# Feed forward: the silu two positions behind its first tap, with four buffers, and the maximum two positions later

**Profile.** One profiled execution on the slowest core, in us unless ns is written; L12 is line 12 of the kernel. 1 busy time (PEld: TensorE's weight loads), 2 busy tenths in 40 slices (PEclk: granted clock), 3 DMA queues, 4 the chain that ended last, 5 costly groups with the idle time before them and its releaser, 6 DMA issues.

```text
span 2776.8 us, 54710 instructions; the slowest of 8 cores (2752.4 to 2776.8 us)
## 1 busy us (share of the span) xinstructions
PE 2250.1 (81%) x17540; PEld 1282.5 (46%) x17540; DVE 1729.3 (62%) x3514; ACT 1615.2 (58%) x2215; POOL 632.3 (23%) x552
## 2 busy tenths in 40 slices
PE   4888888783688888895799999999883678787897
PEld 2434443432455555552345555555531455555553
DVE  3377777424778888884324454445333788888885
ACT  2567788803555555550259999999912655555551
POOL 2222222000122323333232222221000032332332
PEclk9999989896799999998899999999996799999999
DMA  7576775275001111002511000100046101111000
GB/s 208 152 214 203 214 216 188 69 244 180 31 9 46 47 46 39 31 31 76 163 66 32 17 17 17 47 2 2 2 164 222 39 9 47 46 46 39 32 31 31
DMA packets 103864, 230.24 MB, mean 83 GB/s; under 512 B 8226, under 2 KB 57508, under 8 KB 102564
## 3 DMA queue, kind: packets, MB, share of 16 engines
q1 hardware_dynamic: 103588, 226.75, 25.4%
HBM read 184.78 MB, written 41.94 MB: 82 GB/s over the span
## 4 chain that ended last, share of the span: by engine, by line
PE 41%; DVE 16%; DVEq 16%; issue 9%; ACT 7%; DMA 7%; SPq 1%; POOL 1%; ACTq 1%; POOLq 0%
PE f_y L1118 7%; PE s L524 7%; ACT PR L676 5%; DVEq L1340 4%; PE f_h L1102 4%; DVEq L1350 4%; DVE T L1338 4%; PE o0b L546 4%; PE m0b L484 4%; PE s L472 3%; PE o1b L546 3%; DVE HQ L1384 2%; PE m0a L484 2%; DVE U L1341 2%; ACT T L1201 2%
## 5 line engine op out<-in xcount | busy, mean ns | idle before, releaser
L676 ACT ACTIVATE PR<-s,LC 128x1024 bf16<-128x1024 f32 (+1 forms) x832 | 840.1, 1068 | 157.7 <-PE s L524 117.3
L1118 PE MATMUL f_y<-W2T,HQ 128*128 128x512 fp8e4 x2048 | 544.4, 395 | 141.0 <-DVE HQ L1384 124.2
L1102 PE MATMUL f_h<-XQT,W1T 128*128 128x258 bf16 x4096 | 585.0, 291 | 84.4 <-DVE U L1341 78.5
L1102 PEld LDWEIGHTS f_h<-XQT,W1T 128*128 128x128 fp8e4 x4096 | 418.0, 104 | 268.8 <-issue 128.8
L1267 POOL TENSOR_TENSOR HS<-HS,SB 128x1024 f32<-128x1024 f32 x128 | 331.6, 2619 | 343.6 <-ACT SB L1230 343.4
L1210 ACT ACTIVATE HS<-U 128x256 f32<-128x256 f32 x512 | 211.0, 412 | 336.6 <-DVE U L1341 332.0
L1201 ACT ACTIVATE T<-f_h,CONVB,CONVP 128x256 f32<-128x256 f32 x512 | 284.3, 555 | 164.9 <-PE f_h L1102 160.3
L524 PE MATMUL s<-QT,KT 64*128 64x512 bf16 (+3 forms) x1664 | 325.5, 386 | 47.7 <-ACT PR L676 43.7
L1118 PEld LDWEIGHTS f_y<-W2T,HQ 128*128 128x128 bf16 x2048 | 199.8, 100 | 337.6 <-issue 193.8
L1338 DVE SCALAR_TENSOR_TENSOR T<-f_h,CONVP,T 128x256 f32<-128x256 f32 x512 | 245.9, 480 | 173.4 <-ACT T L1201 134.2
L1341 DVE SCALAR_TENSOR_TENSOR U<-f_h,CONVP,T 128x256 f32<-128x256 f32 x512 | 247.7, 484 | 39.4 <-issue 1.3
(11 more groups left out here) (158 smaller groups left out, 2672.0 us busy)
## 6 DMA issues: line engine op xcount, KB each, us to landing
WU<-w SPq DMA_DIRECT2D x64, 512.0 KB, 5.8
AXIN<-w SPq DMA_DIRECT2D x44, 512.0 KB, 5.2
AXIN<-x SPq DMA_DIRECT2D x32, 512.0 KB, 5.7
AXIN<-xb SPq DMA_DIRECT2D x32, 512.0 KB, 5.8
WST<-wqkv SPq DMA_DIRECT2D x24, 512.0 KB, 7.6
xa<-AXIN SPq DMA_DIRECT2D x16, 512.0 KB, 3.5
XIN<-xa SPq DMA_DIRECT2D x16, 512.0 KB, 5.1
W1T<-w1q SPq DMA_DIRECT2D x8, 1024.0 KB, 15.6
```

Of the source, the lines that this page charges most:

```text
L676: s.activation(free_ap(PR, (n % PRING) * 1024 + r * 128, w), free_ap(SC[n % 2], r * 128, w), AF.Exp, scale=0.125, bias=LC[:, 28 + c % 2:29 ...
L1102: mm = t.matmul(g["f_h%d" % (n % 3)][:, 0:XW], W1T[:, d * DH + ch * 128:d * DH + (ch + 1) * 128], XQT[:, x0 + d * XW:x0 + (d + 1) * XW], s ...
L1118: mm = t.matmul(g["f_y%d" % (2 * k + half)][:], HQ[:, (m % QRING) * TCH + k * 128:(m % QRING) * TCH + (k + 1) * 128], W2T[:, ch * D + half ...
```

**Old kernel.**

| | us |
|---|---|
| median of 3 runs | 2779.05 (2775.81 to 2779.69) |
| profiled execution | 2778.31, span of its slowest core 2776.8 |
| busy: TensorE matmuls | 2250.1 (81%) |
| busy: VectorE | 1729.3 (62%) |
| busy: ScalarE | 1615.2 (58%) |
| busy: GpSimd | 632.3 (23%) |

**Reference program.**

```python
def act_quant(x):
    scale = 127.0 / jnp.clip(jnp.max(jnp.abs(x), axis=-1, keepdims=True), 1e-05)
    return jnp.clip(jnp.round(x * scale), -128, 127) / scale

def _L0_ffn_ref(x, w1, conv_w, conv_b, w2):       # D_MODEL 1024, D_HIDDEN 4096
    h = bit_linear(x, w1)                          # act_quant(x) by ternary weights
    h = depthwise_conv1d(h.transpose(0, 2, 1), conv_w, conv_b)   # 3 taps along the sequence
    h = h.transpose(0, 2, 1)
    h = jax.nn.silu(h)
    return bit_linear(h, w2)                       # act_quant(h): maximum over all 4096 of a token
...
x = x + _L0_ffn_ref(_layernorm(x, axis=-1), w1, conv_w, conv_b, w2)
```

**Patch.** ScalarE takes the silu of position p-2, not p-1, behind the first tap of p. U has four buffers, not two, and VectorE waits with the taps of p for the silu of p-4. VectorE folds the maximum of a group of four two positions later: at positions 3, 7, 11, ... instead of 1, 5, 9, ...; in the same iteration it comes before that iteration's rounding into HQ, whose place is unchanged.

```diff
 LAG = 13
 RING = 48
+SLAG = 2
+URING = 4
...
-        n = p - 1
+        n = p - SLAG
         if 0 <= n < NS:
             s.wait_ge(S["conv"], n + 1)
...
             s.activation(HS[:, (n % RING) * TCH:(n % RING + 1) * TCH],
-                         g["U"][:, (n % 2) * TCH:(n % 2 + 1) * TCH],
+                         g["U"][:, (n % URING) * TCH:(n % URING + 1) * TCH],
                          AF.Silu).then_inc(S["silu"], 1)
...
-            ch, b, k = p % HC, p % 2, p % 3
+            ch, b, k = p % HC, p % URING, p % 3
...
             v.wait_ge(S["tap0"], p + 1)
-            if p >= 2:
-                v.wait_ge(S["silu"], p - 1)
+            if p >= URING:
+                v.wait_ge(S["silu"], p - URING + 1)
...
-        if p % 4 == 1 and p > 1 and (p - 5) // 4 < NS // 4:
-            G = (p - 5) // 4
+        if p % 4 == 3 and p > 3 and (p - 7) // 4 < NS // 4:
+            G = (p - 7) // 4
             v.wait_ge(S["habs"], G + 1)
...
-                sb(st, "T0", 3 * TCH); sb(st, "U", 2 * TCH); sb(st, "SB", 2 * TCH)
+                sb(st, "T0", 3 * TCH); sb(st, "U", URING * TCH); sb(st, "SB", 2 * TCH)
```

**Forecast.** TensorE, at most two positions ahead of VectorE, was taken to wait for a later HQ. Quiet 15 plus preludes 45, less 25 and 10 gained, made +25 us: 2804 us, range 2752 to 2845.

**After the run.** Run time went up by 2.8%.

The changed kernel takes 2858.5 us (median of five, 2853.9 to 2859.9) against 2779.7: slower, ratio 1.0281, 95% interval 1.0266 to 1.0296, or 79 us. The profiled execution has a span of 2858.4 us on its slowest core.

A forecast was written before the change was run, and what follows sets the result against it.

The forecast's parts named there:

- The maximum in a gap of VectorE before, on the way to TensorE afterwards: Feed-forward stages: the maximum leaves VectorE's 0.92 us idle gap at position 1 of four for position 3, in front of HQ.
- Quiet positions, 15 us: Roughly 100 feed-forward positions without preludes: HQ comes 0.5 to 0.7 us late per four positions, costing about 15 us.
- Positions with preludes, 45 us: Where HQ is late already, the maximum lengthens the stretch before TensorE's stall: 2.2 us per sixteen positions, some 20 times.
- the maximum's 1.46 us: VectorE's time for the maximum up to the next tap, read from a stretch without a prelude, now added before HQ.
- The lag's gain, 25 us in the first 45 positions: Start of each stage, no second product: taps no longer queue behind silu and absolute value, gaining 12 us per stage.
- 10 in those with preludes: Mixed part of the stages: a further 10 us gained because taps no longer queue behind silu and absolute value.
- Taps that run ahead give TensorE its lead back: Feed-forward stages: the delayed HQ is absorbed, leaving only the 35 us gain, 2744 us; chance of faster 0.30.

**Why the direction was right and the size wrong.**

The prediction was 25 us slower, 2804 us, with an upper bound of 2845; measured was 79 us slower, 2858.5. The main cause of the outcome is that the running maximum now stands in front of the rounding that TensorE's second product waits for (HQ), in the same iteration of VectorE's loop. Behind each prelude, the layer norm and quantisation of a later chunk, it there runs beside GpSimd's multiplications as well, and takes 3.30 us where it takes 1.22 alone. With the maximum put back two positions earlier, and all else of the change kept, the kernel took 2753.1 us, and TensorE's wait for the rounded tile was 114.6 us rather than 192.5: that place alone is worth 105 us.

How the 105 us divide between the order and the overlap is not shown. With the order alone exchanged (the maximum in the same iteration, still stretched, but behind the rounding) the kernel took 2796 us, so 62 us went with the order. With a reduction that reads one tile in the maximum's stead, and so does not stretch, the place was worth 36 to 46 us (2777.2 or 2786.7 against 2741.1). That probably understates the order: behind the reduction the rounding escaped most of GpSimd's multiplications too (12 of 128 roundings over 2 us, where the kernel before had 44), so this run took away more contention than the change had added.

Point by point:

- *The maximum in a gap of VectorE before, on the way to TensorE afterwards.* Right. The kernel of before with the maximum alone moved took 2870.9 us, 93 us more, and TensorE's wait for the rounded tile rose from 124 to 190 us. With the maximum in the same position but behind the rounding, that wait fell to 92 us and the kernel took 2796 us.
- *Quiet positions, 15 us, from a rounded tile late by 0.5 to 0.7 us per four positions.* Right: between the kernels with the maximum two positions apart these parts of the two stages differ by 17 us (198 against 181), and by 18 where the maximum is replaced by the reduction.
- *Positions with preludes, 45 us, from 2.2 us per sixteen positions some 20 times.* This is the step that failed: the term was mis-sized. With the maximum moved alone the part grew by 75 us (784 to 859), and on top of the lag by 88 (771 to 860), or 3.8 to 4.4 us each time (the lag: the silu two positions behind its tap, and four buffers). The sum took the maximum's 1.46 us from rows of 2640 to 2660 us, in which GpSimd did nothing, and carried it into the stretch behind a prelude, where GpSimd multiplies: there the maximum and the gap behind it take 3.6 us, 2.1 more. The trace of before showed that stretch's price on another instruction: rounding took 2.77 us there and 0.68 elsewhere. Over the whole trace the 112 maxima became 32 us longer and the 128 roundings 13 us shorter, since some maxima now take the loss that the rounding behind them had. Two things more have no term in the sum. Every eighth maximum is followed by two folding steps, 0.69 and 0.43 us, which moved in front of the rounding with it. And TensorE was itself busy longer in these positions, 672 us rather than 647, at a granted clock of 0.89 and 0.90 in the two stages rather than 0.93; after a wait of 5.98 us four of its matmuls took 1.86 us at the lower clock level, where 1.03 is usual.
- *The lag's gain, 25 us in the first 45 positions, where a tap no longer queues behind the silu, and 10 in those with preludes.* The direction was right and the size too high: the lag alone gained 22 us by its ratio (interval 14 to 30), in its profiled execution 16 in the first 45 positions of the two stages (192 against 176) and 13 in the positions with preludes. That the maximum's move alone gave 7 us of the first part (192 against 185) was not foreseen.
- *Taps that run ahead give TensorE its lead back* (the way in which it would have been faster). They did run ahead, ScalarE then waited 497 us for f_h; but TensorE in its program's order stands at the second product until the rounded tile is there, and no earlier tap helps that.

Why the maximum stretches and the reduction does not: the Trainium skill, SBUF — State Buffer, "Who interferes with whom", says that VectorE and GpSimd share a pair of ports as an exclusive lock; that a VectorE instruction with two SBUF inputs (against a GpSimd instruction that reads SBUF), or in a mode that uses both ports, contends with GpSimd, and that the one that is second waits out the other's whole instruction; on trn2 `tensor_reduce` never does. The traces here agree: the maximum of two tiles 3.30 against 1.22 us, the rounding 2.77 against 0.68, the reduction at most 1.22 us in 112, the taps (one input in PSUM) 0.48 us throughout. At one prelude of the changed kernel a multiplication of 2.35 us began 0.13 us ahead of the maximum; what was left of it and the maximum's own 1.22 us make 3.44, and the maximum took 3.31.

What stays open is how the two parts combine. Against the lag alone, the late place behind the rounding, with the overlap, costs 43 us (2796 less 2753); the late place in front of it, with the reduction, costs 36 to 46, probably too little for the order; order and overlap together cost 105. TensorE's clock may have a share: in the positions with preludes its matmuls were busy 643 us with the lag alone, 661 with the maximum behind the rounding, 672 in the changed kernel, and 646 and 635 with the reduction at the earlier and the later place. No run separates the clock from the waits. The run with the maximum one position earlier than in the change, 2833.9 us, had as much overlap as the change (1.61 us in the mean against 1.59), and settled nothing.

**What to carry to other kernels.**

Before an instruction is moved, look at what other engines do at its new place, and take its duration from there, or, if it never ran there, from its neighbour that shows the slow form. An instruction that nobody waits for soon belongs behind the one that another engine waits for: with that order alone exchanged, 62 us of the loss went away here (2858.5 to 2796). A run that takes a contention away may take more than the change brought in: look at the neighbours' durations too (the long roundings fell to 12 here, from 44 before the change). A change that couples a gain with a move is worth splitting: its lag alone gained 22 us.

**What the runs showed of the hardware that was not expected.**

Two VectorE instructions in a row can each lose to GpSimd: behind a prelude of the changed kernel the maximum took 3.30 us beside the first of four multiplications, and the rounding, begun 0.3 us after it, 2.45 us beside the next, together with the gap between them 6.1 us where 1.9 us are their times alone. That happened ten times in the two stages. With the reduction in the maximum's stead the two took 1.21 and 1.27 us.
